# Cross-attention and quantised feed-forward: half of the second product turned around, silu on ScalarE

## Chip, cores and metric

One Trainium2 chip, one of its cores. The metric is the device time of one launch in microseconds.

## What is computed

x is [16, 512, 512] float32. First comes a masked cross-attention with its own layer norm and residual (16 heads, 77 keys). Then the feed-forward, of which this text is about, with weights that are stored as integer codes and scaled in groups of 128 rows:

```python
x = x + xattn(layernorm(x), ctx, ctx, mask, ...)
u = layernorm(x)
mu, var = mean(u), var(u)
h = (u - mu) * rsqrt(var + EPS) * ln_gamma + ln_beta
w1 = (fc1_q - 128).reshape(4, 128, 2048) * fc1_scales[:, None, :]     # [512, 2048]
y = silu(h @ w1 + fc1_bias)
w2 = (fc2_q - 128).reshape(16, 128, 512) * fc2_scales[:, None, :]     # [2048, 512]
x = x + (u + 0.5 * (y @ w2 + fc2_bias))
```

The codes of both weights are drawn from 0 to 127.

## The kernel before

There are three stages one after the other: keys and values of all batches, attention over 16 batches, and the feed-forward over 16 batches. The change is in the third, and in the small head of it (`feed_forward_head`) whose constants and first two weight tiles are loaded and dequantised under the second.

**Precision.** Every float32 operand of a product is held as two float32r tiles, HI and LO. A product is then three passes, (HI,HI), (HI,LO), (LO,HI) (`PASSES`). fc1 takes the bare codes as its stationary operand. Their LO tile is measured on VectorE in batch 0 (`peak_of_lo`, `lo_known`); if all of it is zero, the other batches run fc1 in two passes (`others(False)`, and L1517 is left out). As the codes are bare, the scale of each group of 128 rows has to be applied to each group's sum: the four groups k have one PSUM bank each (`g_bank[k]`). ScalarE begins y from bank 0 (L1364, scale and bias per partition), VectorE adds banks 1 to 3 (`add_group`, L1430), each add after the one before it.

**Steps.** A batch has 512 tokens and NF = 16 steps f of 128 hidden features; hidden features lie on partitions, tokens in columns. In step f TensorE does fc1(f), 8 matmuls of 512 columns, then fc2(f-2), which has the activation of 128 tokens as its stationary operand and the scaled weight (512 output columns) as its moving one: 4 token tiles t times 3 passes (L1533), accumulated over all f in `acc`, four PSUM banks. All eight banks are taken.

**Activation.** y holds h @ w1 + b. ScalarE takes tanh(y/2) (L1370), VectorE (1 + tanh) * y (L1436, twice the silu; the weight is scaled by 0.25 for that and for the factor 0.5), ScalarE rounds it to `a` HI (L1377), GpSimd subtracts for `a` LO (L1302). This chain of feature f runs during step f+1, and fc2(f) follows in step f+2. y and a have two buffers each: `begin` of f waits for `a` LO of f-2.

**Order within the queues.** Each engine's queue is an order written out by hand, in `body`, with the work for the next batch spread over the steps: statistics of x at f = 4 to 7 and the layer-norm sums at 7 on VectorE (L1068, L1077 to L1083), the power on GpSimd at 8 (L1110), h from x on ScalarE at 8 and 9 (L1130), four tiles of h turned by TensorE at 10 to 13 (L1493) through g_bank[0] to [3] into `hT`, the residual (`make_r`, L1341, on ScalarE at 12 and 13, x times u_scale plus u_shift; `residual`, L1288, plus half the bias on GpSimd at 14 and 15). The outputs of a batch are added on VectorE in steps 1 and 2 of the next one (L1447: two tiles at f=1, two at f=2). SP stores each 128-token tile as soon as it is ready (L1259) and, when all four have landed, loads the x of the batch after into the same buffer (L1049).

**Batch 0** also dequantises the weights two or three steps ahead: `dequantise` (L1088 codes minus 128, L1090 codes times scale), `split_lo` (L1095), `peak_of_lo` (L1101) on VectorE, `split_hi` (L1135, L1137) on ScalarE, `code_lo` (L1120) on GpSimd.

Batches 2 to 13 run in a hardware loop over pairs.

## Time and profile before

| | us |
|---|---|
| median of 3 runs | 2173.52 |
| lowest, highest | 2173.38, 2175.91 |
| span of the profiled execution, first to last instruction | 2179.5 |
| feed-forward, from the first fc1 matmul to the end | 890.0 to 2179.5 |
| of it batch 0 | 890.0 to 990.6 |

The profiled execution's own time is not among the three runs and isn't listed apart; its span stands 6.0 us above their median. PE is TensorE's matmuls, PEld its weight loads (they overlap), DVE VectorE, ACT ScalarE, POOL GpSimd, SP the queue that issues the DMAs. An end of a matmul is modelled and includes its way through the array, so that rows of one kind are best read by their starts. "[1.26 <-ACT y L1364]" means that the engine sat idle for 1.26 us before it, until ScalarE's L1364 released it. A row with x12 merges twelve instructions: its us run from the first's start to the last's end.

### The profile page before, as it was taken

The numbers are of one execution on the slowest core, as the hardware profiler recorded it, in microseconds if no ns is written. First come the engines' busy times: TensorE is split into PE (matmuls) and PEld (weight loads), VectorE is DVE, ScalarE is ACT, GpSimd is POOL, SyncE is SP. The second block draws the span as 40 slices with busy tenths as digits, with TensorE's granted clock in tenths as the row PEclk, the third lists the DMA queues.
The fourth block names the chain that finished last, engine by engine and source line by source line (L and its number), as shares of the span: only waits on it lengthen the run. The fifth ranks groups of instructions, "written<-read, shape, count | busy, mean of one in ns | idle before, by whom it ended". The sixth has DMA issues, their size and how long they took to land.

```text
span 2179.5 us, 31709 instructions
## 1 busy us (share of the span) xinstructions
PE 2059.2 (94%) x9656; PEld 1676.2 (77%) x9656; DVE 1549.2 (71%) x2294; ACT 1224.8 (56%) x2567; POOL 815.2 (37%) x633
## 2 busy tenths in 40 slices
PE   6779999999999999788999999999999999999999
PEld 6567887888888887566777777777777777777777
DVE  3478888888888886795676667667666666666665
ACT  3266666676666664453555554564555455455453
POOL 1023332333333333453434434443443443444342
PEclk9889999999999999898999999999999999999999
DMA  9712333222332213421011001101101100110100
GB/s 215 167 39 59 102 95 85 77 76 73 100 93 80 83 50 128 150 88 40 1 39 39 6 34 39 39 0 39 39 0 39 39 15 24 39 39 0 39 20 20
DMA packets 148023, 127.87 MB, mean 59 GB/s; under 512 B 88720, under 2 KB 99216, under 8 KB 147936
## 3 DMA queue, kind: packets, MB, share of 16 engines
...
## 4 chain that ended last, share of the span: by engine, by line
PE 36%; issue 9%; POOL 7%; DVE 5%; ACT 1%; DVEq 0%; POOLq 0%; ACTq 0%
PE acc L1533 22%; PE g_bank L1515 7%; PE g_bank L1519 7%; POOL a L1302 3%; DVE y L1430 3%; POOL hT L1295 2%; POOL x L1288 2%; ACT y L1364 1%; PE g_bank L1493 1%; DVE x L1447 1%; DVE w_f L1090 1%; POOL rstds L1110 0%; DVE y L1436 0%; DVE lo_peak L1101 0%; DVE stats L1068 0%
## 5 line engine op out<-in xcount | busy, mean ns | idle before, releaser
L1430 DVE SCALAR_TENSOR_TENSOR y<-g_bank,s_col,y 128x512 f32<-128x512 f32 x768 | 573.9, 747 | 415.3 <-ACT y L1364 381.6
L1533 PE MATMUL acc<-w,a 128*128 128x512 f32 x3072 | 762.2, 397 | 0.2 <-POOL a L1302 0.2
L1533 PEld LDWEIGHTS acc<-w,a 128*128 128x128 f32 x3072 | 576.2, 189 | 138.3 <-POOL a L1302 2.6
L1302 POOL TENSOR_TENSOR a<-y,a 128x512 fp32r<-128x512 f32 x256 | 331.5, 1295 | 613.4 <-ACT a L1377 612.7
L1515 PE MATMUL g_bank<-hT,w 128*128 128x512 f32 x1024 | 415.2, 405 | 31.2 <-DVE y L1430 15.5
L1519 PE MATMUL g_bank<-hT,w 128*128 128x512 f32 x1024 | 404.0, 394 | 0.0
L1364 ACT ACTIVATE y<-g_bank,b_col,s_col 128x512 f32<-128x512 f32 x256 | 199.1, 778 | 322.4 <-PE g_bank L1519 206.1
L1377 ACT ACTIVATE a<-y 128x512 fp32r<-128x512 f32 x256 | 162.2, 634 | 261.7 <-DVE y L1436 261.7
L583 POOL TENSOR_TENSOR prob<-prob,inv 128x1232 f32<-128x1232 f32 x64 | 144.1, 2251 | 432.4 <-DVE inv L765 432.4
L645 ACT ACTIVATE prob<-prob,neg_peak 128x77 f32<-128x77 f32 x1024 | 274.9, 356 | 2.2 <-DVE neg_peak L757 2.2
L1515 PEld LDWEIGHTS g_bank<-hT,w 128*128 128x128 f32 x1024 | 193.6, 189 | 93.8 <-DVE y L1430 26.2
L1519 PEld LDWEIGHTS g_bank<-hT,w 128*128 128x128 f32 x1024 | 193.8, 189 | 41.4
L879 PE MATMUL work<-xT,w_q 128*128 128x512 f32 x768 | 199.2, 409 | 1.4 <-DVE xT L715 1.4
L927 PE MATMUL work<-w_o,aT 128*128 128x512 f32 x768 | 191.6, 399 | 4.2 <-DVE res L772 2.7
L1436 DVE SCALAR_TENSOR_TENSOR y<-th,y 128x512 f32<-128x512 f32 x256 | 194.6, 760 | 0.7 <-ACT th L1370 0.7
L927 PEld LDWEIGHTS work<-w_o,aT 128*128 128x128 f32 x768 | 143.6, 189 | 38.0 <-DVE res L772 3.2
L879 PEld LDWEIGHTS work<-xT,w_q 128*128 128x128 f32 x768 | 143.9, 194 | 31.5 <-DVE xT L715 1.8
L1370 ACT ACTIVATE th<-y 128x512 f32<-128x512 f32 x256 | 159.2, 622 | 12.4 <-DVE y L1430 12.4
L915 PE MATMUL work<-pT,v_diag 103*128 103x512 f32 (+1 forms) x576 | 147.1, 400 | 0.0
L901 PE MATMUL tbank<-ident,prob 128*103 128x128 f32 (+1 forms) x768 | 108.3, 278 | 27.8 <-DVE pT L728 26.3
L892 PE MATMUL score<-k_diag,qT 128*128 128x308 f32 x768 | 126.1, 314 | 3.7 <-DVE prob L745 3.0
L728 DVE TENSOR_TENSOR pT<-tbank,pT 103x512 fp32r<-103x512 f32 (+1 forms) x192 | 125.4, 680 | 3.5 <-ACT pT L635 3.3
...
## 6 DMA issues: line engine op xcount, KB each, us to landing
x_sb<-in_x SPq DMA_DIRECT2D x16, 1024.0 KB, 6.0
res<-in_x SPq DMA_DIRECT2D x64, 256.0 KB, 3.1
x_kept_dram<-res SPq DMA_DIRECT2D x64, 256.0 KB, 2.0
x<-x_kept_dram SPq DMA_DIRECT2D x16, 1024.0 KB, 5.3
out_x<-x SPq DMA_DIRECT2D x64, 256.0 KB, 2.0
w_codes<-in_fc_q SPq DMA_DIRECT2D x32, 256.0 KB, 3.0
...
```

The source lines that it names most:

```text
L645: ins = nc.scalar.activation(tile, tile, ACT.Exp, scale=1.0, bias=neg_peak[:, g, t * HG + j:t * HG + j + 1])
L879: mm = nc.tensor.matmul(to[:, :], w_q[:, s, k, g * P:(g + 1) * P], xT[:, m, k, :], start=(i == 0 and k == 0), stop=(i == 2 and k == KT - 1))
L927: mm = nc.tensor.matmul(to[:, :], aT[:, par, s, g, t * P:(t + 1) * P], w_o[:, m, g, :], start=(i == 0 and g == 0), stop=(i == 2 and g == K ...
L1302: nc.gpsimd.tensor_tensor(a[:, f % 2, LO, :], y[:, f % 2, :], a[:, f % 2, HI, :].bitcast(F32), ALU.subtract).then_inc(a_lo, 1)
L1364: nc.scalar.activation(y[:, f % 2, :], g_bank[0][:, :], ACT.Identity, scale=s1_col[:, 0, f:f + 1], bias=b1_col[:, f:f + 1]).then_inc(y_beg ...
L1370: nc.scalar.activation(th[:, f % 2, :], y[:, f % 2, :], ACT.Tanh, scale=0.5).then_inc(th_done, 1)
L1377: nc.scalar.activation(a[:, f % 2, HI, :], y[:, f % 2, :], ACT.Copy).then_inc(a_hi, 1)
L1430: nc.vector.scalar_tensor_tensor(out=y[:, f % 2, :], in0=g_bank[k][:, :], scalar=s1_col[:, k, f:f + 1], in1=y[:, f % 2, :], op0=ALU.mult, ...
L1436: nc.vector.scalar_tensor_tensor(out=y[:, f % 2, :], in0=th[:, f % 2, :], scalar=1.0, in1=y[:, f % 2, :], op0=ALU.add, op1=ALU.mult).then_ ...
L1515: nc.tensor.matmul(g_bank[k][:, :], w[f][:, C_HI, cols], hT[par][:, HI, k, :], start=True, stop=False)
L1519: nc.tensor.matmul(g_bank[k][:, :], w[f][:, C_HI, cols], hT[par][:, LO, k, :], start=False, stop=True).then_inc(g_full, 1)
L1533: mm = nc.tensor.matmul(acc[:, t, :], a[:, f % 2, s, t * P:(t + 1) * P], w[f][:, W2 + m, :], start=(f == 0 and i == 0), stop=(f == NF - 1 ...
```

## The change

Of the 512 output columns of the second product, the first DW = 256 stay as they are (`fc2_rows`: activation stationary, three passes, 256 moving columns, scaled weight; two token tiles now share a PSUM bank). The last 256 are turned around (`fc2_turned`): the bare codes of 2 x 128 output columns are the stationary operand and the activation with its 512 tokens the moving one, in two passes after batch 0, since bare codes have no LO part. As the codes are bare, each f's sum has its own scale, per partition: it goes to its own bank (`z_bank[c]`, two banks, one for each c), and VectorE adds it, scaled, into `z_sum` in SBUF (`sum_z`, two instructions per f, behind the three adds of the step). After the last f TensorE turns `z_sum` back into g_bank[0] and [1] (`turn_z`, f=2 of the next batch), from where VectorE adds it to x (`output_turned`); `output_rows` takes two token tiles at once.

The weight tile of an f keeps its 2048 words per partition: 768 codes HI, 768 LO (512 of fc1, 256 of fc2), 256 scaled HI, 256 LO. It is loaded by four DMAs instead of three. The peak of LO is taken over the 768.

The activation is ScalarE's Silu, twice: once rounded into `a` HI, once in float32 in place for GpSimd's subtraction; tanh and VectorE's product go, and the weights are scaled by 0.5. make_r moves from ScalarE (f = 12, 13, two tiles each) to VectorE (f = 11 to 14, one each, and f = 2 to 5 of batch 0). SP stores a batch when all of its outputs are done. The constants have two arrays more (scale and bias of the turned columns, per partition), halved on VectorE.

```diff
+NS = 2
+DW = DM - NS * P
+CODES = DM + NS * P
+CODE_HI, CODE_LO = slice(0, CODES), slice(CODES, 2 * CODES)
+W2_HI, W2_LO = slice(2 * CODES, 2 * CODES + DW), slice(2 * CODES + DW, 2 * CODES + 2 * DW)
+W_ROW = 2 * CODES + 2 * DW
...
+        sp.dma_start(w_codes[f][:, CODES:CODES + DM].rearrange("p (k n) -> p k n", n=P),
+                     q1.rearrange("(k p) n -> p k n", p=P)[:, :, rows]).then_inc(w_in[f % LOADS], 16)
+        sp.dma_start(w_codes[f][:, CODES + DM:2 * CODES], q2[rows, DW:]).then_inc(w_in[f % LOADS], 16)
+        sp.dma_start(w_codes[f][:, W2_LO], q2[rows, 0:DW]).then_inc(w_in[f % LOADS], 16)
+        sp.dma_start(w_f32[f][:, W2_HI], s2[f, 0:DW].partition_broadcast(P)).then_inc(w_in[f % LOADS], 16)
...
-        dve.wait_ge(w_in[f % LOADS], 48 * (f // LOADS + 1))
-        nc.vector.tensor_scalar(w_f32[f][:, C_LO, :], w_codes[f][:, C_LO, :], -ZERO_POINT, None,
+        dve.wait_ge(w_in[f % LOADS], 64 * (f // LOADS + 1))
+        nc.vector.tensor_scalar(w_f32[f][:, CODE_LO], w_codes[f][:, CODE_LO], -ZERO_POINT, None,
                                 ALU.add).then_inc(c_f, 1)
-        nc.vector.scalar_tensor_tensor(out=w_f32[f][:, W2 + LO, :], in0=w_codes[f][:, W2 + LO, :], scalar=-ZERO_POINT,
-                                       in1=w_f32[f][:, W2 + HI, :], op0=ALU.add, op1=ALU.mult).then_inc(w_f, 1)
+        nc.vector.scalar_tensor_tensor(out=w_f32[f][:, W2_LO], in0=w_codes[f][:, W2_LO], scalar=-ZERO_POINT,
+                                       in1=w_f32[f][:, W2_HI], op0=ALU.add, op1=ALU.mult).then_inc(w_f, 1)
...
-        nc.gpsimd.tensor_tensor(w[f][:, C_LO, :], w_f32[f][:, C_LO, :], w[f][:, C_HI, :].bitcast(F32),
+        nc.gpsimd.tensor_tensor(w[f][:, CODE_LO], w_f32[f][:, CODE_LO], w[f][:, CODE_HI].bitcast(F32),
...
-        nc.scalar.activation(w[f][:, C_HI, :], w_f32[f][:, C_LO, :], ACT.Copy).then_inc(c_hi, 1)
+        nc.scalar.activation(w[f][:, CODE_HI], w_f32[f][:, CODE_LO], ACT.Copy).then_inc(c_hi, 1)
         act.wait_ge(w_f, f + 1)
-        nc.scalar.activation(w[f][:, W2 + HI, :], w_f32[f][:, W2 + LO, :], ACT.Copy,
-                             scale=0.25).then_inc(w2_hi, 1)
+        nc.scalar.activation(w[f][:, W2_HI], w_f32[f][:, W2_LO], ACT.Copy, scale=0.5).then_inc(w2_hi, 1)
...
-        th = sb("th", [P, 2, SEQ])
         a = sb("a", [P, 2, 2, SEQ], F32R)
-        acc = ctx.enter_context(nc.psum_tensor("acc", [P, TT, 512], F32))
+        z_sum = sb("z_sum", [P, NS, SEQ])
+        acc = ctx.enter_context(nc.psum_tensor("acc", [P, TT, DW], F32))
+        z_bank = [ctx.enter_context(nc.psum_tensor(f"z_bank{c}", [P, 512], F32)) for c in range(NS)]
...
-        NEXT_RES = {12: (0, 1), 13: (2, 3)}
+        NEXT_RES = {11: 0, 12: 1, 13: 2, 14: 3}
...
+                    sp.wait_ge(out_ready, b * OUTS + OUTS)
                     for t in range(TT):
-                        sp.wait_ge(out_ready, b * TT + (t + 1))
...
+                    pool.wait_ge(silu_done, b * NF + (f + 1))
...
-            def tanh(b, f):
-                if exists(b):
-                    act.wait_ge(added, (b * NF + (f + 1)) * ADDS)
-                    nc.scalar.activation(th[:, f % 2, :], y[:, f % 2, :], ACT.Tanh, scale=0.5).then_inc(th_done, 1)
-
-            def a_his(b, f):
+            def activate(b, f):
                 if exists(b):
                     n = b * NF + f
-                    act.wait_ge(a_done, n + 1)
-                    wait(act, f2_done, n - 1)
-                    nc.scalar.activation(a[:, f % 2, HI, :], y[:, f % 2, :], ACT.Copy).then_inc(a_hi, 1)
+                    act.wait_ge(added, (n + 1) * ADDS)
+                    wait(act, z_full, (n - 1) * NS)
+                    nc.scalar.activation(a[:, f % 2, HI, :], y[:, f % 2, :], ACT.Silu).then_inc(a_hi, 1)
+                    nc.scalar.activation(y[:, f % 2, :], y[:, f % 2, :], ACT.Silu).then_inc(silu_done, 1)
...
-                    tanh(*back(b, f, 1))
                     if late:
                         h_his(b + 1, 1 - par, NEXT_H[f - 1])
-                    a_his(*back(b, f, 1))
+                    activate(*back(b, f, 1))
...
+            def make_r(b, par, t):
+
+                if exists(b):
+                    dve.wait_ge(h_done, b * TT + (t + 1))
+                    nc.vector.tensor_scalar(x2[par][:, t, :], x2[par][:, t, :], u_scale[:, t:t + 1],
+                                            u_shift[:, t:t + 1], ALU.mult, ALU.add).then_inc(r_done, 1)
...
-            def activate(b, f):
-                if exists(b):
-                    dve.wait_ge(th_done, b * NF + (f + 1))
-                    nc.vector.scalar_tensor_tensor(out=y[:, f % 2, :], in0=th[:, f % 2, :], scalar=1.0,
-                                                   in1=y[:, f % 2, :], op0=ALU.add, op1=ALU.mult).then_inc(a_done, 1)
-
-            def outputs(b, par, tiles):
-                if exists(b):
-                    for t in tiles:
-                        if t < TT - 1:
-                            dve.wait_ge(acc_full, b * (TT - 1) + (t + 1))
+            def sum_z(b, f):
+
+                if exists(b):
+                    n = b * NF + f
+                    for c in range(NS):
+                        dve.wait_ge(z_full, n * NS + (c + 1))
+                        if f:
+                            dve.wait_ge(z_summed, (n - 1) * NS + (c + 1))
+                            nc.vector.scalar_tensor_tensor(out=z_sum[:, c, :], in0=z_bank[c][:, :],
+                                                           scalar=s2_col[:, c, f:f + 1], in1=z_sum[:, c, :],
+                                                           op0=ALU.mult, op1=ALU.add).then_inc(z_summed, 1)
                         else:
-                            dve.wait_ge(f2_done, b * NF + NF)
-                        dve.wait_ge(res_done, b * TT + (t + 1))
-                        nc.vector.tensor_tensor(x2[par][:, t, :], acc[:, t, :], x2[par][:, t, :],
-                                                ALU.add).then_inc(out_ready, 1)
+                            wait(dve, z_turned, (b - 1) * NS + (c + 1))
+                            nc.vector.tensor_scalar(z_sum[:, c, :], z_bank[c][:, :], s2_col[:, c, f:f + 1],
+                                                    b2_col[:, c:c + 1], ALU.mult, ALU.add).then_inc(z_summed, 1)
+
+            def output_rows(b, par, j):
+
+                if exists(b):
+                    dve.wait_ge(acc_full, b * PAIRS + (j + 1))
+                    dve.wait_ge(res_done, b * TT + TT)
+                    rows = x2[par][:, 2 * j:2 * j + 2, 0:DW]
+                    nc.vector.tensor_tensor(rows, acc[:, 2 * j:2 * j + 2, :], rows, ALU.add).then_inc(out_ready, 1)
+
+            def output_turned(b, par, c):
+
+                if exists(b):
+                    dve.wait_ge(z_turned, b * NS + (c + 1))
+                    rows = x2[par][:, :, DW + c * P:DW + (c + 1) * P]
+                    nc.vector.tensor_tensor(rows, g_bank[c][:, :].rearrange("p (t n) -> p t n", n=P), rows,
+                                            ALU.add).then_inc(out_ready, 1)
 
             def start():
                 head.dequantise(dve, UNDER)
 
             def body(b, par):
                 for f in range(NF):
-                    if f == 2:
-                        outputs(b - 1, 1 - par, (2,))
                     add_group(b, f, 1)
-                    if f == 2:
-                        outputs(b - 1, 1 - par, (3,))
-                    activate(*back(b, f, 1))
                     if first(b) and AHEAD <= f + 1 < NF:
                         head.peak_of_lo(dve, f + 1)
                     add_group(b, f, 2)
                     if first(b) and f + AHEAD + 1 < NF:
                         head.dequantise(dve, f + AHEAD + 1)
+                    add_group(b, f, 3)
                     if f == 1:
-                        outputs(b - 1, 1 - par, (0, 1))
-                    add_group(b, f, 3)
+                        output_rows(b - 1, 1 - par, 0)
+                        output_rows(b - 1, 1 - par, 1)
+                    if f == 2:
+                        output_turned(b - 1, 1 - par, 0)
+                        output_turned(b - 1, 1 - par, 1)
                     if first(b) and f + AHEAD < NF:
                         head.split_lo(dve, f + AHEAD)
                     if first(b) and f == NF - AHEAD:
@@ -1476,10 +1496,19 @@
                         head.token_stats(dve, b + 1, 1 - par, (NEXT_STATS[f],), x2[1 - par])
                     if f == max(NEXT_STATS):
                         head.layernorms(dve, b + 1)
+                    if first(b) and f in (2, 3, 4, 5):
+                        make_r(0, 0, f - 2)
+                    if f in NEXT_RES:
+                        make_r(b + 1, 1 - par, NEXT_RES[f])
+                    sum_z(*back(b, f, 2))
 
             def end():
-                activate(LAST, NF - 1)
-                outputs(LAST, 1, range(TT))
+                sum_z(LAST, NF - 2)
+                output_rows(LAST, 1, 0)
+                output_rows(LAST, 1, 1)
+                sum_z(LAST, NF - 1)
+                output_turned(LAST, 1, 0)
+                output_turned(LAST, 1, 1)
...
+                    if f == 3 and k < NS and exists(b - 1):
+                        pe.wait_ge(out_ready, (b - 1) * OUTS + PAIRS + (k + 1))
...
-            def fc2(b, f):
+            def fc2_rows(b, f):
+
+                if not exists(b):
+                    return
+                pe.wait_ge(a_lo, b * NF + (f + 1))
+                if first(b):
+                    pe.wait_ge(w2_lo, f + 1)
+                for t in range(TT):
+                    if f == 0 and t % 2 == 0 and exists(b - 1):
+                        pe.wait_ge(out_ready, (b - 1) * OUTS + (t // 2 + 1))
+                    for i, (s, m) in enumerate(PASSES):
+                        mm = nc.tensor.matmul(acc[:, t, :], a[:, f % 2, s, t * P:(t + 1) * P],
+                                              w[f][:, (W2_HI, W2_LO)[m]],
+                                              start=(f == 0 and i == 0 and t % 2 == 0),
+                                              stop=(f == NF - 1 and i == 2), skip_group_check=True)
+                    if f == NF - 1 and t % 2:
+                        mm.then_inc(acc_full, 1)
+
+            def fc2_turned(b, f, lo):
+
                 if not exists(b):
                     return
                 n = b * NF + f
-                pe.wait_ge(a_lo, n + 1)
-                if first(b):
-                    pe.wait_ge(w2_lo, f + 1)
-                for t in range(TT):
-                    if f == 0 and exists(b - 1):
-                        pe.wait_ge(out_ready, b * TT + (t - 3))
-                    for i, (s, m) in enumerate(PASSES):
-                        mm = nc.tensor.matmul(acc[:, t, :], a[:, f % 2, s, t * P:(t + 1) * P], w[f][:, W2 + m, :],
-                                              start=(f == 0 and i == 0), stop=(f == NF - 1 and i == 2))
-                    if f == NF - 1 and t < TT - 1:
-                        mm.then_inc(acc_full, 1)
-                mm.then_inc(f2_done, 1)
+                for c in range(NS):
+                    hi, lows = (slice(part.start + DM + c * P, part.start + DM + (c + 1) * P)
+                                for part in (CODE_HI, CODE_LO))
+                    if n_is_later(b, f):
+                        pe.wait_ge(z_summed, (n - 1) * NS + (c + 1))
+                    nc.tensor.matmul(z_bank[c][:, :], w[f][:, hi], a[:, f % 2, HI, :], start=True, stop=False)
+                    if lo:
+                        nc.tensor.matmul(z_bank[c][:, :], w[f][:, lows], a[:, f % 2, HI, :], start=False, stop=False)
+                    nc.tensor.matmul(z_bank[c][:, :], w[f][:, hi], a[:, f % 2, LO, :],
+                                     start=False, stop=True).then_inc(z_full, 1)
+
+            def n_is_later(b, f):
+                return f > 0 or not first(b)
+
+            def turn_z(b, c, used):
+
+                if exists(b):
+                    group_used(*used, c)
+                    pe.wait_ge(z_summed, (b * NF + NF - 1) * NS + (c + 1))
+                    for t in range(TT):
+                        mm = nc.tensor.transpose(g_bank[c][:, t * P:(t + 1) * P], z_sum[:, c, t * P:(t + 1) * P],
+                                                 ident[:, :])
+                    mm.then_inc(z_turned, 1)
...
-                    fc2(*back(b, f, 2))
+                    fc2_rows(*back(b, f, 2))
+                    if f == 2:
+                        for c in range(NS):
+                            turn_z(b - 1, c, (b, f))
+                    fc2_turned(*back(b, f, 2), lo)
...
-                fc2(LAST, NF - 2)
-                fc2(LAST, NF - 1)
+                for f in (NF - 2, NF - 1):
+                    fc2_rows(LAST, f)
+                    fc2_turned(LAST, f, lo)
+                for c in range(NS):
+                    turn_z(LAST, c, (LAST, NF - 1))
```

## Rows read from the trace of the kernel before

**Rows 1.** The page: busy us of each engine, share of the span, instructions.
```profile
PE 2059.2 (94%) x9656; PEld 1676.2 (77%) x9656; DVE 1549.2 (71%) x2294; ACT 1224.8 (56%) x2567; POOL 815.2 (37%) x633
```

**Rows 2.** Windows, one batch: length, busy us and count per engine, clock, DMA.
```profile
1203.06:1280.62 77.56, 76.98 (x338) 61.33 (x337) 50.35 (x80) 41.65 (x65) 33.29 (x28) 1.00 0.08 28
```

**Rows 3.** Timeline, one step of a batch: start, us, engine, line, instruction, idle before.
```profile
1507.29 0.40 PE L1515 MATMUL g_bank<-hT,w 128*128 128x512 f32 x1
...
1508.77 0.75 DVE L1430 SCALAR_TENSOR_TENSOR y<-g_bank,s_col,y 128x512 f32<-128x512 f32 x1 [1.26 <-ACT y L1364]
...
1509.15 2.96 PE L1533 MATMUL acc<-w,a 128*128 128x512 f32 x12
...
1510.03 1.53 DVE L1430 SCALAR_TENSOR_TENSOR y<-g_bank,s_col,y 128x512 f32<-128x512 f32 x2
...
1511.48 0.68 DVE L1068 BATCH_NORM_STATS2 stats<-x 128x6 f32<-128x512 f32 x1
...
1511.95 0.40 PE L1515 MATMUL g_bank<-hT,w 128*128 128x512 f32 x1
```

**Rows 4.** Timeline of GpSimd: the first and the last of seven batches' powers.
```profile
1125.59 1.67 POOL L1110 TENSOR_TENSOR rstds<-var_eps,minus_half 128x8 f32<-128x8 f32 x1 [0.99 <-DVE neg_mean L1083]
...
1590.69 1.67 POOL L1110 TENSOR_TENSOR rstds<-var_eps,minus_half 128x8 f32<-128x8 f32 x1 [0.99 <-DVE neg_mean L1083]
```

**Rows 5.** Timeline of TensorE in step f=10: four transposes and what follows.
```profile
1523.14 0.60 PE L1493 MATMUL g_bank<-ident,h 128*128 128x128 f32 x4
...
1523.49 3.05 PE L1533 MATMUL acc<-w,a 128*128 128x512 f32 x12
```

**Rows 6.** Timeline of TensorE in the attention: scores of 308 columns.
```profile
524.90 1.93 PE L892 MATMUL score<-k_diag,qT 128*128 128x308 f32 x12
526.99 0.64 PE L901 MATMUL tbank<-ident,prob 128*102 128x128 f32 x4 [0.16 <-DVE pT L728]
```

**Rows 7.** The page's costliest groups: count | busy us, mean ns | idle before.
```profile
L1533 PEld LDWEIGHTS acc<-w,a 128*128 128x128 f32 x3072 | 576.2, 189 | 138.3 <-POOL a L1302 2.6
L1302 POOL TENSOR_TENSOR a<-y,a 128x512 fp32r<-128x512 f32 x256 | 331.5, 1295 | 613.4 <-ACT a L1377 612.7
...
L1377 ACT ACTIVATE a<-y 128x512 fp32r<-128x512 f32 x256 | 162.2, 634 | 261.7 <-DVE y L1436 261.7
...
L1370 ACT ACTIVATE th<-y 128x512 f32<-128x512 f32 x256 | 159.2, 622 | 12.4 <-DVE y L1430 12.4
```

**Rows 8.** Single lines of VectorE: duration ns min/median/max, first and last start.
```profile
L1430 DVE SCALAR_TENSOR_TENSOR y<-g_bank,s_col,y x768: 723/750/754, 893.0 to 2168.9; 128x512 f32<-128x512 f32 x192
...
L1088 DVE TENSOR_SCALAR w_f<-w_codes x16: 417/1142/1491, 862.7 to 977.0; 128x512 f32<-128x512 int32 x16
...
L1090 DVE SCALAR_TENSOR_TENSOR w_f<-w_codes,w_f x16: 679/1756/1787, 863.0 to 978.0; 128x512 f32<-128x512 int32 x16
```

**Rows 9.** Timeline of VectorE and SP around one batch's outputs.
```profile
1484.17 3.44 SPq L1259 DMA_DIRECT2D out_x<-x  x4
...
1486.43 0.68 DVE L1447 TENSOR_TENSOR x<-acc,x 128x512 f32<-128x512 f32 x1
...
1489.43 0.41 SPq L1049 DMA_DIRECT2D x<-x_kept_dram  x1
```

**Rows 10.** The page's DMA issues: count, KB each, us to landing.
```profile
x<-x_kept_dram SPq DMA_DIRECT2D x16, 1024.0 KB, 5.3
out_x<-x SPq DMA_DIRECT2D x64, 256.0 KB, 2.0
```

**Rows 11.** Groups of ScalarE over the whole span: the table loads.
```profile
L295 ACT ACT_TABLE_LOAD x1 | 1.3, 1283 | 0.7 <-PEq L1634 0.7
```

**Rows 12.** Timeline of VectorE, batch 0: two third adds, six steps apart.
```profile
916.96 0.74 DVE L1430 SCALAR_TENSOR_TENSOR y<-g_bank,s_col,y 128x512 f32<-128x512 f32 x1
...
960.55 0.74 DVE L1430 SCALAR_TENSOR_TENSOR y<-g_bank,s_col,y 128x512 f32<-128x512 f32 x1
```

**Rows 13.** Timeline of TensorE: where the last step of the last batch begins.
```profile
2165.27 0.40 PE L1515 MATMUL g_bank<-hT,w 128*128 128x512 f32 x1
```

116 lines of the change are left out of this document (56 added, 60 removed).

## Prediction

> **What bounds the kernel now.** I read the page's engine shares first: TensorE is busy 94%, VectorE 71% [rows 1]. Then the stretches: over one batch of the feed-forward TensorE is busy 76.98 of 77.56 us, VectorE 50.35 [rows 2]. So there the order of matmuls sets the time, at a granted clock of 1.00 (the 2.4 GHz level). Then the timeline of one step f: it starts at 1507.29 and the next at 1511.95, 4.66 us for 20 matmuls of 512 columns, 0.233 us each [rows 3]. The 12 of `acc` take 2.80 of that. The period of a batch is (1590.69 - 1125.59)/6 = 77.5 us [rows 4]. Sixteen steps make 74.6; the four turned tiles of h cost 4 x 0.35 = 1.4 (one set of four delays the product behind it from 1523.14 to 1523.49 [rows 5]); 1.5 us are waits.
>
> **What the change does to TensorE.** Per step 8 matmuls of fc1 stay (1.86 us). The row half of the second product keeps 12 matmuls at 256 columns, the turned half has 4 of 512 (0.93 us). No row shows 256 columns. The nearest is 308: the next product starts 2.09 us after 12 scores do, 0.16 of it waiting, and from first to last start it is (1.93 - 0.303)/11 = 0.148 [rows 6], each with its own weight load. From 308 to 512 columns the pitch rises by 0.085 us for 204 columns, 0.417 ns each, which is one column per cycle; on that line 256 columns take 0.126. Four transposes of 128 columns come every (0.60 - 0.27)/3 = 0.11 us [rows 5], so a load can follow at least that fast. Ends: 0.109 and 0.148, and beyond them 0.19, if the load (189 ns in its row [rows 7]) could not hide; I take 0.126. Rows: 12 x 0.126 = 1.52. The step is 1.86 + 1.52 + 0.93 = 4.31 us, 0.35 less. A batch is 69.0 + 1.4 + 0.7 for the eight transposes that turn z back = 71.1, where it was 76.0 without waits.
>
> The Trainium skill, "TensorE: Matmul & The Clock Gate", section "Part 3: Packing small matmuls — row/col tiling", says that a weight load overlaps a running matmul only if it goes to other rows of the array. These loads all fill 128 rows; by that rule and the page's 128/1.2 = 107 ns for a load, an estimate for a 256-column matmul is 107 + 107 = 0.213 us and the sum would end near 2364. The trace disagrees: 308 columns alone are 128 ns at 2.4 GHz, and 0.148 leaves 20 ns for a load.
>
> **VectorE.** Removed per step: the product that finishes the activation. Added: two accumulations z (PSUM times a column scale plus SBUF), the same form as `y<-g_bank`, which took 723 to 754 ns in all 768 cases, so a collision with GpSimd isn't in them [rows 8]. A dependent pair of them starts 0.78 apart (1.53 - 0.75), an independent instruction 0.67 after (1510.03 to 1511.48 [rows 3]). A step has 2 x 0.78 + 3 x 0.67 = 3.57. Per batch 57.1; plus 4 statistics 2.6, layer-norm sums 0.9, four outputs 2.7 (half the instructions have two tiles of half width: same elements), and four make_r moved here from ScalarE. The nearest row for make_r, an SBUF-to-SBUF TENSOR_SCALAR of 512, spans 417 to 1491 ns, median 1142 [rows 8]; I read the short end as alone, the long one as beside a GpSimd instruction. GpSimd's `a` subtraction (1.295 us [rows 7]) runs at that place of the step, so 1.1 each, 4.4. Sum 67.7 of TensorE's 71.1: VectorE fits, but only just, and its queue is in order.
>
> **Where the two meet**, from a step's start: add 1 can't start before 1.48 (as now, 1508.77 - 1507.29 [rows 3]), add 3 ends at 3.76, z for c=0 starts at 4.05 and VectorE is free at 5.4, that is 1.1 into the next step. Slack against reuse of g_bank[3] by fc1: 4.31 + 1.40 - 3.76 = 1.95.
> - f=1 and 2: outputs add 1.3 each. VectorE is free at 2.0 in f=2 and 1.9 in f=3. TensorE's new wait for g_bank[1] (read by output_turned) costs 0.1 at f=3.
> - f=4: today the last output ends at 1487.11, the load of the next x is issued at 1489.43 and lands 5.3 later, 7.6 after that output [rows 9]. Now all four stores wait for the last turned output: 3 more issues of 0.36 make 8.7; at most, if 1 MB written costs as 1 MB read (5.3 instead of 2.0 [rows 10]), 10.9. The statistics want it 7.6 after. VectorE stands there for 1.1 to 3.3; I take 2.0, and behind it are z of f-2 and add 1 of f=5.
> - It then starts steps 5 to 7 at 3.3, inside the slack, loses it at f=7 (layer-norm sums), and TensorE waits 0.6 for g_bank[2] and [3] at f=9. By f=10 it is made up. Without the late load the same count gives no wait at f=9.
> - f=11: the transposes wait for add 1, as today, 0.5; at f=13, 14 for h_scaled, 0.3 each, as today; f=10 0.1; restarts 0.5 together.
> Waits are 2.4 per batch instead of 1.5. Batch: 73.5, gain 4.0, over 15 batches **-60**.
>
> **Other new waits.** fc2_turned waits for z of the step before: that ends 1.1 into the step and is wanted 3.38 into it, so 2.3 late costs nothing; the next fc1 is queued behind it. turn_z waits for the last z of the batch before (done at f=1) and for add 1 of f=2, which ends at 2.8 where TensorE comes at 3.38. z of f=0 waits for turn_z, one step earlier in its own queue. The low-part subtraction on GpSimd waits for the second silu instead of one copy: counted next. On SP a weight step has four DMAs for three, and two constants more are loaded under the attention; SP waits for VectorE in both places. GpSimd's residual has half the width: less work, off the path.
>
> **ScalarE and GpSimd.** Two silus replace tanh and copy (622 and 634 ns [rows 7]); make_r leaves. With begin ended at 1.44 (add 1 starts right after it), the silus end at 2.7 and `a`'s low part at 4.1; the next begin is at 4.97 and needs that buffer y, fc2_rows wants `a` later still. Cost nothing; what hides it is 0.9 us of slack, and each us beyond delays begin and all three adds. Today's chain (tanh, VectorE's product, copy, subtraction) is 0.7 longer and gets by. One table load more, 1.28 [rows 11]: +1, if it falls on the first tiles of h; 0, if beside VectorE's batch 0.
>
> **Batch 0** is VectorE's: third adds from 916.96 to 960.55 are six steps of 7.27 [rows 12]. Added 1.34 (two z), taken 0.60, longer codes (768) +0.5, shorter scaled weights (256) -0.5: +0.74 in 14 steps is 10, and make_r 3: **+13**, bounds 5 (the scaled dequantisation, median 1756 ns, falls towards its undisturbed 679 [rows 8]) and 20. The fourth weight DMA per f is issued on SP, which waits anyway.
>
> **Tail:** today 14.0 us from the last fc1 (2165.27) to the end of the span [rows 13]. TensorE ends 1.6 earlier, then come z, eight transposes, a turned output and four stores together: +2 (1 to 4).
>
> Sum: -60 + 13 + 1 + 2 = -44. The sum is against a span of 2179.5; its own time isn't listed, and the span lies 6.0 above the median of 2173.5. I carry the difference to the median: **2129**.
>
> **Rivals.**
> 1. VectorE becomes the bound: the x load lands late (3.3) and the make_r collisions take 1.5. In steps 5 to 9 TensorE then waits some 1.5 more per batch, and batch 0 takes 20: 2129 + 22 + 7 = 2158. For: 95% load, in order. Against: collisions are not seen with PSUM inputs. Chance 0.17.
> 2. Pitch of 308 for 256: 12 x 0.0216 x 240 steps = +62, of which waits that vanish give back 15: 2176, no change. 0.07. The point at which the gain is gone is 0.147.
> 3. Slower: the weight load doesn't hide behind 107 ns of streaming. Place: the 12 matmuls of fc2_rows; price 12 x (0.189 - 0.126) = 0.76 per step, 181 in all, less 15: 2295. It decides from 0.147 on. For: the load's row lasts longer than the stream. Against: transposes at 0.11 with loads of 128 columns. 0.06. The page's rule above is this case at a higher price.
> 4. Silu and Identity don't share a table: two loads of 1.28 in each step make ScalarE 2.03 + 2.56 = 4.6 and more with its other work: +150 or worse. The one load of the whole trace [rows 11] shows that Exp, Tanh, Identity and Copy share one; Silu isn't shown. 0.03.
> 5. The turned half doesn't run in 2 passes but in 3. That needs a code whose low part isn't 0; fc2's codes have the range of fc1's, and fc1 runs 2 passes after batch 0 (338 matmuls in a batch [rows 2] are 16 x 20, 16 transposes and 2 of a cut step). Under 0.01.
> 6. Fewer waits than today (pitch 0.109 or no late load): 2129 - 22 - 8 = 2099. 0.06.
> The forecast's own case has 0.61, from 2107 to 2150.
>
> **Numbers.** The range takes the forecast's case, rival 1 and part of 6: 2103 to 2163; outside are 2, 3, 4 and some of 6. The measurement tells 0.2% (4.3 us) from no change. Faster: 0.61 + 0.17 + 0.06 + a little of 2 = 0.86; same 0.04; slower 0.10.
>
> **What would show it.** In the new profile: fc2_rows' 12 matmuls within 1.5 us of starts (pitch 0.126; 0.148 or 0.19 speak for 2 or 3); batch period 73.5; z's instruction at 0.75; make_r near 1.1; statistics at f=4 waiting for a DMA; g_bank waiting for `y` once per batch around f=9; one more table load. The forecast is wrong if VectorE has under 2% idle in a batch, or if the step without extra work isn't 4.3.

## The result, and the profile after

The changed kernel takes 2108.57 us, median of four runs (2107.78 to 2111.01); the kernel before took 2174.72 beside it (2173.38 to 2178.51). The ratio is 0.9691, 95% interval 0.9678 to 0.9705: 66 us faster, where 44 were forecast and 2129 was the predicted time. It lies inside the range, 20 us below the forecast.

The page of the changed kernel, busy time of each engine, its share of the span, and instructions:

```profile
span 2109.1 us, 35893 instructions
PE 1981.1 (94%) x10836; PEld 1668.6 (79%) x10836; DVE 1767.9 (84%) x2616; ACT 1155.3 (55%) x2504; POOL 787.1 (37%) x633
```

Against [rows 1] VectorE went from 71% to 84% and TensorE stayed at 94%: TensorE has less to do and is still the engine that sets the time. The costliest groups of the page (count | busy us, mean ns | idle before, what ended it), beside [rows 7, 8]:

```profile
L1436 DVE SCALAR_TENSOR_TENSOR y<-g_bank,s_col,y 128x512 f32<-128x512 f32 x768 | 575.0, 749 | 79.8 <-ACT y L1371 39.2
L1317 POOL TENSOR_TENSOR a<-y,a 128x512 fp32r<-128x512 f32 x256 | 331.4, 1295 | 562.1 <-ACT y L1380 562.1
L1563 PEld LDWEIGHTS acc<-w,a 128*128 128x128 f32 x3072 | 400.4, 189 | 20.9 <-POOL a L1317 0.8
L1563 PE MATMUL acc<-w,a 128*128 128x256 f32 x3072 | 412.1, 284 | 0.4 <-POOL a L1317 0.4
L1447 DVE SCALAR_TENSOR_TENSOR z_sum<-z_bank,s_col,z_sum 128x512 f32<-128x512 f32 x480 | 336.4, 742 | 21.2 <-PE z_bank L1583 19.1
L1379 ACT ACTIVATE a<-y 128x512 fp32r<-128x512 f32 x256 | 159.2, 622 | 14.7 <-DVE y L1436 12.5
L1380 ACT ACTIVATE y<-y 128x512 f32<-128x512 f32 x256 | 158.6, 620 | 0.0
```

The new accumulation takes 742 ns, the silus 622 and 620. A matmul of 256 columns lasts 284 ns by itself; what counts is how often one starts. TensorE's timeline of one step (start us, us, engine, line, instruction, how many in a row: fc1's first and last matmul, the twelve of the row half, the first of the four turned ones), to be held against [rows 3]:

```profile
1490.95 0.39 PE L1546 MATMUL g_bank<-hT,w 128*128 128x512 f32 x1
...
1492.58 0.40 PE L1549 MATMUL g_bank<-hT,w 128*128 128x512 f32 x1
1492.81 1.59 PE L1563 MATMUL acc<-w,a 128*128 128x256 f32 x12
...
1494.24 0.39 PE L1580 MATMUL z_bank<-a,w 128*128 128x512 f32 x1
```

Eight matmuls of fc1 start in 1.86 us as before; twelve of 256 columns start in 1494.24 - 1492.81 = 1.43 us, 0.119 each; four turned ones of 512 columns take 0.93. A step is 4.21 us where it was 4.66.

GpSimd's powers, once per batch, give the period (as [rows 4]):

```profile
1037.82 1.69 POOL L1119 TENSOR_TENSOR rstds<-var_eps,minus_half 128x8 f32<-128x8 f32 x1 [3.15 <-DVE neg_mean L1091]
...
1993.12 1.67 POOL L1119 TENSOR_TENSOR rstds<-var_eps,minus_half 128x8 f32<-128x8 f32 x1 [3.16 <-DVE neg_mean L1091]
```

Thirteen periods: (1993.12 - 1037.82)/13 = 73.48 us. The same thirteen were (2056.13 - 1047.90)/13 = 77.56 before. TensorE's own work is 16 x 4.21 + 1.4 + 0.7 = 69.5, so 4.0 us of each batch are waits or slow matmuls.

**Where those 4.0 us are.** The waits of VectorE and of TensorE from 1040 to 2000 us, by line and releaser (us in total, times, longest us):

```profile
DVE y L1436 <- ACT y L1371: 31.3, 73, 2.3
DVE stats L1076 <- DMA x<-x_kept_dram: 30.3, 13, 3.4
DVE z_sum L1447 <- PE z_bank L1583: 16.9, 31, 2.1
```

```profile
PE g_bank L1546 <- issue: 8.5, 5, 2.0
PE g_bank L1522 <- DVE y L1436: 3.5, 13, 0.3
PE z_bank L1580 <- DVE z_sum L1447: 2.1, 3, 0.9
```

The second row of VectorE's is the late load of x that the prediction expected at f=4: once per batch, 2.3 us on average. One batch's stores (SP), the load behind them, and the statistics that want it, in the timeline:

```profile
1451.29 1.88 SPq L1274 DMA_DIRECT2D out_x<-x  x4
1455.51 0.41 SPq L1056 DMA_DIRECT2D x<-x_kept_dram  x1
...
1460.74 0.69 DVE L1076 BATCH_NORM_STATS2 stats<-x 128x6 f32<-128x512 f32 x1 [1.83 <-DMA x<-x_kept_dram]
```

The load leaves 4.2 us after the stores begin and lands 5.2 later; VectorE's in-order queue stands for 1.83 us.

The third row of TensorE's waits is what that brings about now and then. Far more often it is TensorE's weight loads (PEld) that wait a little for VectorE, in the same stretch:

```profile
PEld g_bank L1546 <- DVE y L1436: 19.4, 54, 0.6
PEld z_bank L1580 <- DVE z_sum L1447: 12.7, 34, 1.1
```

They do so behind the late load: from one step's first fc1 matmul to the next one's, as means over batches 2 to 13, f=5, 6, 8 and 9 take 4.59, 4.54, 4.61 and 4.58 us and f=7 4.22, which is 1.5 us per batch above five steps of 4.21.

The first row of TensorE's waits was not expected: "issue" means that it waited for nothing that the profile shows. Five times, once per turn of the loop over pairs of batches, 1.5 to 2.0 us pass at the first matmul of the pair; the kernel before has no such wait there. One of them in the timeline of TensorE, and the windows around it (length, PE busy, PEld busy, DVE, ACT, POOL, granted clock, DMA share, GB/s):

```profile
1508.69 0.40 PE L1583 MATMUL z_bank<-a,w 128*128 128x512 f32 x1
1510.85 0.49 PE L1546 MATMUL g_bank<-hT,w 128*128 128x512 f32 x1 [1.77 <-issue]
...
1511.44 0.63 PE L1546 MATMUL g_bank<-hT,w 128*128 128x512 f32 x1
1511.87 0.63 PE L1549 MATMUL g_bank<-hT,w 128*128 128x512 f32 x1
```

```profile
1508.00:1510.00 2.00, 1.08 (x6) 0.56 (x4) 1.96 (x4) 0.00 (x0) 1.32 (x2) 1.00 0.04 8
...
1512.00:1514.00 2.00, 2.00 (x6) 1.52 (x5) 1.26 (x2) 1.58 (x3) 0.28 (x1) 0.50 0.01 4
```

After the pause the granted clock falls to 0.50, the 1.2 GHz level, and matmuls of 512 columns start every 0.43 us instead of 0.23. The eight of fc1 take 1514.01 - 1510.85 = 3.16 us for 1.86. That followed two of the five pauses (the 6 us behind them have a mean clock of 0.72; behind the other three it is 1.00). The step that begins there takes 5.86 and 5.84 us in these two turns and 4.33 in the other three, so the low clock adds 1.5 us to pauses of 1.8 and 2.0. Over 13 batches the five pauses and the low clock are some 1.0 us per batch. So the 4.0 us are 1.5 behind the late load, 1.0 at the loop's turn, and 1.5 of the kind that the kernel before has (77.5 against 76.0 without waits).

**Where the 70.4 us of the span went** (2179.5 - 2109.1). The first fc1 matmul starts at 885.42 instead of 890.03: -4.6, behind the attention, which is unchanged, and the head, which is not (in the ten profiles of this study it starts between 885.4 and 894.1, and 8.7 apart in the changed kernel and e3, which do the same up to there). Batch 0, from there to the first of batch 1, is 116.9 before (to 1006.94; the 990.6 in the table ahead is where its last step begins) and 111.0 now: -5.9. From batch 1 to the end 1172.6 before, 1112.7 now: -59.9. In batch 0 VectorE's two dequantising instructions are these now (columns as above; what they took before stands at e2):

```profile
L1096 DVE TENSOR_SCALAR w_f<-w_codes 128x768 f32<-128x768 int32 x13 | 10.0, 768 | 0.0
...
L1098 DVE SCALAR_TENSOR_TENSOR w_f<-w_codes,w_f 128x256 f32<-128x256 int32 x13 | 8.1, 621 | 0.0
```

### The profile page after: what moved, and what is told of

It is laid out like the page before. It is cut to its first block, busy times and chain, and to the rows that moved or that the text cites. A ratio compares the mean times of both kernels' runs of the same rounds, so it can differ in the third digit from the quotient of the medians.

```text
span 2109.1 us, 35893 instructions
## 1 busy us (share of the span) xinstructions
PE 1981.1 (94%) x10836; PEld 1668.6 (79%) x10836; DVE 1767.9 (84%) x2616; ACT 1155.3 (55%) x2504; POOL 787.1 (37%) x633
## 3 DMA queue, kind: packets, MB, share of 16 engines
q8 instruction: 82, 1.34, 0.3%
## 4 chain that ended last, share of the span: by engine, by line
PE 37%; DVE 11%; issue 4%; DMA 3%; ACT 1%; SPq 1%; DVEq 0%; POOL 0%; POOLq 0%; ACTq 0%
PE acc L1563 12%; PE g_bank L1546 8%; PE g_bank L1549 7%; DVE y L1436 7%; PE z_bank L1580 4%; PE z_bank L1583 4%; DVE z_sum L1447 3%; DMA x<-x_kept_dram 2%; PE g_bank L1522 1%; DMA out_x<-x 1%; ACT y L1371 1%; SPq L1274 1%; DVE stats L1076 1%; DVE x L1468 0%; DVE mv L1085 0%
## 5 line engine op out<-in xcount | busy, mean ns | idle before, releaser
L1563 PEld LDWEIGHTS acc<-w,a 128*128 128x128 f32 x3072 | 400.4, 189 | 20.9 <-POOL a L1317 0.8
L1563 PE MATMUL acc<-w,a 128*128 128x256 f32 x3072 | 412.1, 284 | 0.4 <-POOL a L1317 0.4
L1447 DVE SCALAR_TENSOR_TENSOR z_sum<-z_bank,s_col,z_sum 128x512 f32<-128x512 f32 x480 | 336.4, 742 | 21.2 <-PE z_bank L1583 19.1
L1580 PE MATMUL z_bank<-a,w 128*128 128x512 f32 x512 | 207.4, 405 | 3.8 <-DVE z_sum L1447 3.1
L1583 PE MATMUL z_bank<-a,w 128*128 128x512 f32 x512 | 201.2, 393 | 0.0
L1380 ACT ACTIVATE y<-y 128x512 f32<-128x512 f32 x256 | 158.6, 620 | 0.0
```

What stands on the lines that cost most here:

```text
L1447: nc.vector.scalar_tensor_tensor(out=z_sum[:, c, :], in0=z_bank[c][:, :], scalar=s2_col[:, c, f:f + 1], in1=z_sum[:, c, :], op0=ALU.mult, ...
L1563: mm = nc.tensor.matmul(acc[:, t, :], a[:, f % 2, s, t * P:(t + 1) * P], w[f][:, (W2_HI, W2_LO)[m]], start=(f == 0 and i == 0 and t % 2 == 0),
L1580: nc.tensor.matmul(z_bank[c][:, :], w[f][:, hi], a[:, f % 2, HI, :], start=True, stop=False)
L1583: nc.tensor.matmul(z_bank[c][:, :], w[f][:, hi], a[:, f % 2, LO, :], start=False, stop=True).then_inc(z_full, 1)
```

## The experiments

The account held here is the prediction's own: a matmul costs its columns and a small gap, VectorE fits unless something makes it late, silu is small on ScalarE. The rivals are in each expectation, and theory A there is the one that the author held for that run. All ratios are to the kernel before, measured beside each: its median was 2174.72 beside the changed kernel, 2179.65 beside e1 to e4 and 2177.64 beside f1 to f4. Period is the mean of 13 periods of the powers; batch 0 is first fc1 matmul to first of batch 1.

| kernel | us, median | ratio, 95% interval | period | batch 0 |
|---|---|---|---|---|
| before | 2174.72 | 1 | 77.56 | 116.9 |
| changed | 2108.57 | 0.9691 (0.9678 to 0.9705) | 73.48 | 111.0 |
| e1 split at 256 | 2202.01 | 1.0098 (1.0082 to 1.0115) | 79.02 | 115.3 |
| e2 silu only | 2156.86 | 0.9893 (0.9876 to 0.9909) | 76.95 | 101.6 |
| e3 statistics late | 2095.10 | 0.9606 (0.9590 to 0.9622) | 71.88 | 113.1 |
| e4 tanh back | 2217.20 | 1.0183 (1.0160 to 1.0206) | 78.47 | 135.3 |
| f1 rows in 128 | 2395.19 | 1.1001 (1.0984 to 1.1018) | 91.27 | 115.9 |
| f2 make_r on ScalarE | 2100.36 | 0.9648 (0.9634 to 0.9661) | 72.43 | 108.7 |
| f3 GpSimd narrow | 2166.48 | 0.9938 (0.9922 to 0.9954) | 77.55 | 106.0 |
| f4 e3 and f2 | 2087.70 | 0.9584 (0.9570 to 0.9597) | 71.47 | 111.5 |

**e1, the price of narrow matmuls by itself.** The kernel before, each of the second product's matmuls in two of 256 columns.

```diff
-  mm = nc.tensor.matmul(acc[:, t, :], a[...], w[f][:, W2 + m, :], ...)
+  for lo_c, hi_c in ((0, 256), (256, 512)):
+      mm = nc.tensor.matmul(acc[:, t, lo_c:hi_c], a[...], w[f][:, W2 + m, lo_c:hi_c], ...)
```

> The kernel before, with each matmul of fc2 (512 moving columns) issued as two of 256 columns with the same stationary tile; same sums. Theory A (a 256-column matmul comes every 0.119 us wherever it stands): 24 x 0.119 = 2.86 for 12 x 0.233 = 2.80, so +0.06 per step, about +14 us, ratio near 1.007. Theory B (the forecast's 0.126 holds where no neighbour is as short as in the changed kernel): +0.23 per step, +55 us, ratio 1.025. Theory C (0.119 is low because something else was removed): pitch 0.148 or more, over +170 us.

Measured +0.98%, 22 us. TensorE's timeline in a step:

```profile
1746.30 0.39 PE L1515 MATMUL g_bank<-hT,w 128*128 128x512 f32 x1
...
1748.16 3.02 PE L1534 MATMUL acc<-w,a 128*128 128x256 f32 x24
1751.03 0.39 PE L1515 MATMUL g_bank<-hT,w 128*128 128x512 f32 x1
```

From first to last start (3.02 - 0.283)/23 = 0.119 us, and a step takes 4.73 for 4.66 [rows 3], so the split itself is worth 0.07 us per step and 1.1 per batch. The period grew by 1.5. The pause at the loop's turn is there too (1.38 to 1.80 us, five times, one of them followed by a mean clock of 0.72) and makes some 0.9 of it, while the wait of the kernel before at f=2 (steps of 5.21 us, here 4.86) gives 0.4 back. This kernel has nothing of the change but more TensorE instructions. So the pause comes with the longer code of the loop, but it doesn't grow with it: f1, with the most matmuls of all, has pauses of 1.0 to 1.5 us. The page's row of the queue that loads instructions agrees (packets, MB, share); in e1, where before has 33 packets and 0.54 MB and the changed kernel 82 and 1.34:

```profile
q8 instruction: 97, 1.59, 0.3%
```

By the Trainium skill, "Runtime: NRT & Kernel Launch", section "Instruction fetch mechanics", a taken branch to code outside the two pages of instructions that the engine holds waits for a fetch; the rows above agree with that, but no run here varied the size of the loop alone to find where it begins.

**f1, the floor under narrow matmuls.** The changed kernel, the row half in 24 matmuls of 128 columns.

```diff
-  mm = nc.tensor.matmul(acc[:, t, :], a[...], w[f][:, (W2_HI, W2_LO)[m]], ...)
+  for at in (0, P):
+      mm = nc.tensor.matmul(acc[:, t, at:at + P], a[...], w[f][:, of + at:of + at + P], ...)
```

> The changed kernel with the 12 row matmuls of 256 columns as 24 of 128, each with its own weight load; work and output are the same. Theory A (a load hides behind the running matmul, and the pitch is what the columns stream, but never under a floor that the load sets): four transposes of 128 columns came every 0.11 us, so 24 x 0.11 = 2.6 us per step in place of 1.43, a step of 5.4, +280 us or so: 2390. Rival B (the load costs nothing at all, the pitch is the columns' 0.053 plus 0.012): 24 x 0.065 = 1.57, a step of 4.35, +35 us: 2145. Rival C (a load of 189 ns doesn't hide): 24 x 0.19 = 4.6, +760 us.

```profile
1703.46 2.79 PE L1565 MATMUL acc<-w,a 128*128 128x128 f32 x24
```

(2.79 - 0.273)/23 = 0.109 us from start to start, at a granted clock of 1.00 (window of 1604 to 1786): the floor of theory A, 2395 measured for 2390 expected. Half the columns save only 0.010 us, since something else sets the pace now. That it is the weight load is argued, not shown: every matmul of these kernels has a load of its own. So 0.119 at 256 columns is just above that floor, and cutting a moving tile below 256 columns gains next to nothing. The rule of the Trainium skill that the prediction weighed ("TensorE: Matmul & The Clock Gate", "Part 3") would put streaming and load one after the other; with the 128/1.2 = 107 ns for a load that the same page states in "LDWEIGHTS (loading the stationary operand)", 24 matmuls of 53 ns would take 3.8 us by estimate. The row has 2.6: these loads, on all 128 rows, do overlap the running matmul; what is left is a floor of 0.109, near the page's 107 ns, though each load's own row lasts 192.

**e2, silu alone.** The kernel before, with Silu twice on ScalarE and VectorE's product `y<-th,y` gone.

```diff
-  nc.scalar.activation(th[:, f % 2, :], y[:, f % 2, :], ACT.Tanh, scale=0.5)
-  nc.scalar.activation(a[:, f % 2, HI, :], y[:, f % 2, :], ACT.Copy)
+  nc.scalar.activation(a[:, f % 2, HI, :], y[:, f % 2, :], ACT.Silu)
+  nc.scalar.activation(y[:, f % 2, :], y[:, f % 2, :], ACT.Silu)
...
-  nc.vector.scalar_tensor_tensor(out=y[...], in0=th[...], scalar=1.0, in1=y[...], ...)
```

> The kernel before with the second half of the change alone: Silu twice on ScalarE, no tanh, no product on VectorE, weights scaled by 0.5; the second product stays unturned. Theory A (batch 0 gained because VectorE lost an instruction per step and with it meetings with GpSimd): batch 0 is 8 to 15 us shorter, the other batches gain at most 0.3 us each since TensorE fills them: about 2160, ratio 0.993 to 0.995. Theory B (batch 0 gained because the scaled weights are only 256 wide): batch 0 as before less 5, ratio 0.998 or above.

Measured -1.07%, 23 us, more than expected. Period -0.6; batch 0 is 15.3 shorter, 116.9 to 101.6. VectorE's groups in that stretch, first before, then e2:

```profile
L1090 DVE SCALAR_TENSOR_TENSOR w_f<-w_codes,w_f 128x512 f32<-128x512 int32 x14 | 21.5, 1534 | 0.0
L1088 DVE TENSOR_SCALAR w_f<-w_codes 128x512 f32<-128x512 int32 x13 | 14.5, 1114 | 0.0
...
L1436 DVE SCALAR_TENSOR_TENSOR y<-th,y 128x512 f32<-128x512 f32 x15 | 11.0, 736 | 0.0
```

```profile
L1090 DVE SCALAR_TENSOR_TENSOR w_f<-w_codes,w_f 128x512 f32<-128x512 int32 x14 | 17.2, 1228 | 0.0
...
L1088 DVE TENSOR_SCALAR w_f<-w_codes 128x512 f32<-128x512 int32 x13 | 8.9, 687 | 0.0
```

The product's 11.0 us are gone, and the two dequantising instructions, which nobody changed, lost 9.9 us. Why shows in the timelines of VectorE and GpSimd before:

```profile
957.77 1.15 DVE L1088 TENSOR_SCALAR w_f<-w_codes 128x512 f32<-128x512 int32 x1
958.85 1.78 DVE L1090 SCALAR_TENSOR_TENSOR w_f<-w_codes,w_f 128x512 f32<-128x512 int32 x1
```

```profile
957.34 1.31 POOL L1302 TENSOR_TENSOR a<-y,a 128x512 fp32r<-128x512 f32 x1 [3.81 <-ACT a L1377]
958.59 1.48 POOL L1120 TENSOR_TENSOR w<-w_f,w 128x512 fp32r<-128x512 f32 x1
```

Each VectorE instruction starts within GpSimd's and ends some 0.3 to 0.6 us after it: 958.92 after 958.65, 960.63 after 960.07. Read so, VectorE stands until about the end of GpSimd's instruction, and a step with its instructions in other places meets GpSimd less often. L1090 in e2 (duration ns min/median/max, to be held against [rows 8]) fits that:

```profile
L1090 DVE SCALAR_TENSOR_TENSOR w_f<-w_codes,w_f x16: 678/686/1782, 864.7 to 965.2; 128x512 f32<-128x512 int32 x16
```

There is nothing between 0.69 and 1.7 us in either kernel: 11 of the 16 took the long form before, 7 in e2. That GpSimd makes the long form was an argument; f3 tests it.

**f3, the meeting with GpSimd taken away.** The kernel before; GpSimd's subtraction of batch 0 is cut to 8 columns (and is a product there), and ScalarE writes the low part of fc1's codes as zeros, which they are for these inputs.

```diff
+  nc.scalar.activation(w[f][:, C_LO, :], w_f32[f][:, C_LO, :], ACT.Copy, scale=0.0)
...
-  nc.gpsimd.tensor_tensor(w[f][:, C_LO, :], ..., ALU.subtract)
+  nc.gpsimd.tensor_tensor(w[f][:, C_LO, 0:8], ..., ALU.mult)
```

> The kernel before, with GpSimd's subtraction w<-w_f of batch 0 (1.3 to 1.5 us, 14 times) cut from 512 columns to 8, and the rest written by ScalarE (one instruction of 0.6 us more per step, the low part of the codes is 0). Nothing of VectorE's work is changed. Theory A (VectorE's instructions with both operands in SBUF are held until GpSimd's running instruction ends): the scaled dequantisation L1090 falls from a mean of 1534 ns towards 0.7 to 1.0 us, batch 0 gets 6 to 12 us shorter. Rival B (1.5 us is what this instruction takes with its operands): L1090 stays within 0.1 us of 1534 and batch 0 within 2 us, or gets longer by ScalarE's added work. Batches after 0 stay at 77.5.

VectorE's groups in its batch 0:

```profile
L1088 DVE TENSOR_SCALAR w_f<-w_codes 128x512 f32<-128x512 int32 x13 | 14.5, 1118 | 0.0
L1090 DVE SCALAR_TENSOR_TENSOR w_f<-w_codes,w_f 128x512 f32<-128x512 int32 x14 | 10.6, 760 | 0.0
```

L1090 went from 1534 to 760 ns with not one of its operands changed, batch 0 from 116.9 to 106.0, the whole kernel 0.62% down. L1088, which has one input and still meets GpSimd's `a<-y,a`, stayed at 1.1 us. Rival B is out: 0.7 us is the instruction (15 of the 16 take it now), and the rest was GpSimd. By the Trainium skill, "SBUF — State Buffer", "Who interferes with whom", a VectorE instruction with two SBUF inputs and a GpSimd instruction that reads SBUF lock each other out in whole; the rows agree (0.68 alone, up to 1.8 here), and the accumulations with one input in PSUM stayed at 723 to 754 in all 768 cases [rows 8]. Two inputs are not the condition in every case here: L1088 has one SBUF input and was held too, 1.15 us for 0.42.

**e3, the wait for x.** The changed kernel, statistics one step later.

```diff
-  NEXT_STATS = {4: 0, 5: 1, 6: 2, 7: 3}
+  NEXT_STATS = {5: (0,), 6: (1,), 7: (2, 3)}
```

> The changed kernel with the statistics of the next x at f = 5, 6 and 7 (two in 7) instead of 4 to 7. Theory A (VectorE's wait of 1.8 to 3.4 us for x at f=4 is what costs TensorE most of its waits in a batch): the wait goes and with it 1 to 1.5 us per batch, 15 to 22 us in all, ratio to the changed kernel 0.990 to 0.993. Theory B (TensorE's waits have other causes, mostly loop and transposes): under 5 us.

By the two ratios (0.9606 against 0.9691) 0.9% of the changed kernel's time went, 19 us, and the period fell by 1.6, 22 us in 14 periods. (The span fell by only 11.6, since here the feed-forward starts 8.7 us later, in unchanged code, and batch 0 is 2.1 longer.) Waits of VectorE from 1040 to 2000 in this run:

```profile
DVE y L1436 <- ACT y L1371: 33.3, 82, 2.2
DVE z_sum L1447 <- PE z_bank L1583: 19.4, 41, 2.1
```

The row of the DMA is gone, and so is TensorE's wait for `z_sum`; its loads' wait for `y` is 1.8 us instead of 19.4, and the steps f=5 to 9 take 4.21 or 4.22 each. So the late load, 2.3 us of VectorE's waiting per batch, cost 1.5 of them, and VectorE had 0.8 of slack left there. The other 0.1 is the low clock, which followed one of the five pauses here and two in the changed kernel.

**e4, the turned half without silu.** The changed kernel with tanh, VectorE's product and the copy back in their places.

```diff
-  nc.scalar.activation(a[:, f % 2, HI, :], y[:, f % 2, :], ACT.Silu)
-  nc.scalar.activation(y[:, f % 2, :], y[:, f % 2, :], ACT.Silu)
+  nc.scalar.activation(th[:, f % 2, :], y[:, f % 2, :], ACT.Tanh, scale=0.5)
+  nc.scalar.activation(a[:, f % 2, HI, :], y[:, f % 2, :], ACT.Copy)
...
+  nc.vector.scalar_tensor_tensor(out=y[...], in0=th[...], scalar=1.0, in1=y[...], ...)
```

> The changed kernel with the old activation (tanh and copy on ScalarE, the product on VectorE, scales 0.25). VectorE then has 3.57 + 0.67 = 4.24 us of work in each step and 10.6 more per batch, 78.4 against TensorE's 69.5. Theory A (VectorE was within 5% of being the bound): 78.4 to 80 us per batch, +75 to +100 us on the changed kernel, 2185 to 2210, so slower than the kernel before. Theory B (VectorE has more room than counted): under +40 us.

Now 1.8% slower than before, 7 us above the range expected. A window of two batches, and the same in e3 (columns as above):

```profile
1225.32:1383.62 158.30, 149.91 (x819) 120.50 (x818) 148.86 (x233) 77.42 (x121) 64.94 (x57) 0.99 0.08 28
```

```profile
1189.03:1333.19 144.16, 141.62 (x818) 122.08 (x817) 131.34 (x201) 74.23 (x121) 62.72 (x56) 1.00 0.09 31
```

VectorE is busy 94% of the stretch in e4 and TensorE has 8.4 us without work in two batches, against 2.5 in e3. VectorE sets the time: 0.67 us of product per step, 10.7 per batch, is 5.0 more period, as expected, and 24 us more of batch 0, where the miss lies. There the product itself takes 10.4, and L1098, not one of whose operands changed, went from 621 to 1652 ns:

```profile
L1098 DVE SCALAR_TENSOR_TENSOR w_f<-w_codes,w_f 128x256 f32<-128x256 int32 x14 | 23.1, 1652 | 0.0
```

So with the product back in VectorE's order the meetings with GpSimd are back too. Neither half of the change gives its gain by adding up: the turned half alone loses some 38 us, silu alone gains 23, both together gain 66.

**f2 and f4, the last of VectorE's new load.** The changed kernel with make_r back on ScalarE (one tile each at f = 11 to 14, where the kernel before had two each at 12 and 13), and this with e3's edit.

```diff
-  nc.vector.tensor_scalar(x2[par][:, t, :], x2[par][:, t, :], u_scale[...], u_shift[...], ALU.mult, ALU.add)
+  nc.scalar.activation(x2[par][:, t, :], x2[par][:, t, :], ACT.Identity, scale=u_scale[...], bias=u_shift[...])
```

> The changed kernel with make_r back on ScalarE where it was before. VectorE loses 4 x 0.85 us per batch and 8 x 0.71 in batch 0. Theory A (VectorE's late steps now come from the statistics that wait for x, which stays): the batch's period stays at 73.5 within 0.5 us, batch 0 gets 3 to 6 us shorter if ScalarE has the room; total 0 to -10 us against the changed kernel. Rival B (VectorE bounds the batch): 3.4 us per batch come off, -50 us. Rival C (ScalarE's chain of begin and two silus is as tight as VectorE's queue): slower, +5 to +20 us.

> The changed kernel with both: statistics one step later (as in the run that took the wait for x away) and make_r on ScalarE. Theory A (the two are separate): the period of 71.9 of the late statistics stays, batch 0 gets 3 to 6 us shorter: 2090 (2084 to 2097). Rival C (ScalarE too tight): above 2100.

f2 is 9 us below the changed kernel, at the end of theory A's range, but not as A had it: the period fell by 1.05, not by 0.5 at most, and batch 0 by 2.3, not 3 to 6. The pause at the loop's turn among TensorE's waits there, 1040 to 2000:

```profile
PE g_bank L1550 <- issue: 5.2, 5, 1.3
```

The pauses are shorter, 1.0 us for 1.7, and behind all five, in f2 and in f4, the granted clock stays at 1.00: that is half of the 1.05. The other half is in the steps f=5 and 8, 4.26 and 4.43 us for 4.59 and 4.61, where VectorE's longest wait for x is 2.2 us and not 3.4. How moving work from VectorE to ScalarE shortens the pauses and these waits isn't shown. f4 has the period at 71.47, and at 2087.7 us it is the fastest kernel of the study, 4.2% below the kernel before and 1.1% below the changed one. Its batch 0, 111.5, isn't shorter than the changed kernel's, against the expectation.

## Why the prediction was right, and where it was not

- **The bound.** TensorE's matmuls set the time before and after, as the prediction read from [rows 1, 2]. Right.
- **The pitch, 0.126.** Too long by 0.007: 0.119 in the changed kernel and in e1. The line through 308 and 512 columns assumed a gap that stays the same below; it is 0.020 at both of those, 0.012 at 256 and 0.056 at 128, which is the floor of f1. Mis-sized: 12 x 0.007 x 240 steps = 20 us too little gained. Rivals 2 and 3 (0.148, 0.189) are excluded by the same rows.
- **Waits, 2.4 per batch.** Measured 4.0 beyond TensorE's work. The late x was there and VectorE's wait for it of the size given (2.0 forecast, 2.3 measured on average), but what it costs TensorE was put at 0.6, at f=9 alone, and is 1.5, in f=5, 6, 8 and 9. The prediction had steps 5 to 7 inside the slack and z's lateness free; the weight loads' waits for `y` and `z_sum` show neither was. And the pauses at the loop's turn, with the low clock behind two of them, were put at nothing and are 1.0. The errors of pitch and of waits cancel, which is luck: 73.5 forecast, 73.48 measured, for wrong halves. From batch 1 to the end -60 and +2 for the tail were forecast, -59.9 measured. The tail itself is 2109.1 - 2092.21 = 16.9 us from the start of the last step, where it was 14.2 [rows 13]: 2.7 more (2 forecast).
- **Batch 0, +13: the step that failed.** It became 5.9 shorter. VectorE's new work was near the forecast: the accumulations of z take 19.7 us (18.8 forecast), make_r 5.7 (3). The product that went was worth 11.0 us by itself, not 0.60 x 14 = 8. What was mis-sized is the dequantisation, entered as +0.5 for longer codes and -0.5 for shorter scaled weights, nothing in sum: L1088 and L1090 took 36.0 us, L1096 and L1098 take 18.1, while the two instructions behind them went only from 20.9 to 22.6. Narrower weights are the smaller part of that (a short case of L1098 is 0.41 us, one of L1090 0.68); the rest is that fewer meet GpSimd, 4 of 16 for L1098 where it was 11 of 16. The prediction had read the long cases as such meetings, and then moved VectorE's order without asking which of them that undoes, except in its lower bound of 5. How much of it belongs to which half of the change can't be told by adding: the turned half costs 9.4 us on top of silu (111.0 - 101.6) and 18.4 without it (e4 against before), and silu alone is worth 15.3.
- **make_r, 1.1 us.** 849 ns in the mean from batch 1 on (median of all 745, range 527 to 1526): not every one meets GpSimd. 4 x 0.25 = 1 us per batch too much of VectorE's work.
- **ScalarE.** One table load of 1.28 us more in the whole trace, as forecast, behind which Silu, Copy and Identity alternate with no further one; rival 4 is out.
- **Rival 1** (VectorE as the bound) did not come true, but e4 shows how near: 0.67 us per step more and the change is a loss.
- **The start**, 4.6 us earlier, was nobody's forecast; between kernels with the same code up to there it scatters by more than that.

In the sum, against the span (-44 forecast, -70.4 measured): batch 0 with its table load was missed by 20, the start by 5, and the rest by 2.
